# Filler products on TensorE, constants in two arrays, later one-hot rows and new instruction orders in an eight-core attention kernel

## The diff under test

TensorE gets filler products of 128x128 weights with 224 columns of a zero tile `idle`, whose results nobody reads (`busyh.n.k`: k of them into a spare part of `head_ps`; `busyz.k`: k into `out_unit`) or which add zero to an accumulation under way (`zero.n.h.k`). There are 78 of them at fixed places, 63 of the first two kinds and 15 of the third, the last at `zero.6.1.4`. The nine arrays of constants become two, `first` (128 x 419 floats) and `second`, each with one DMA on SyncE's queue: `first` behind the two halves of x of sample 0, `second` behind sample 1. The one-hot rows become steps of the order. The orders of all five engines are rewritten.

```diff
+    "PE":    busyh.0.11 onehot.0 onehot.1 mean.0 var.0 busyh.0.2 wide.0.0 bias.0 mean.1 busyh.0.2 wide.0.1 var.1
+        busyh.0.6 wide.1.0 busyh.0.1 bias.1 busyh.0.1 mean.2 busyh.0.2 var.2 wide.1.1 bias.2 busyh.0.1 heads.0
+        wide.2.0 mean.3 busyh.1.1 var.3 wide.2.1 bias.3 rmax.0 busyh.1.6 wide.3.0 busyh.1.2 heads.1 busyz.2
+        mean.4 sums.0 wide.3.1 var.4 rmax.1 busyz.3 wide.4.0 heads.2 sums.1 wide.4.1 rmax.2 busyz.5 sums.2
+        wide.5.0 heads.3 inv.0.0 busyz.5 rho.0.0 busyz.2 rmax.3 busyh.4.3 inv.0.1 busyh.4.3 heads.4 rho.0.1
...
+    "DVE":
+        stats.0 stats.1 mr.0 const.0 stats.2 cum.0.0 stats.3 cum.0.1 mr.1 ratio.0.0 stats.4 cum.1.0 mr.2
...
         def _(sp):
             for h, done in enumerate((x_first_half, x_loaded[0])):
                 sp.dma_start(half(xt[0], h), x_v[0, :, h * HALF:(h + 1) * HALF]).then_inc(done, 16)
+            sp.dma_start(early_sb[:, :], first).then_inc(early, 16)
             for n in range(1, N):
                 sp.dma_start(xt[n][:, :], x_v[n, :, :]).then_inc(x_loaded[n], 16)
-                if n == 2:
-                    for t, src in late_loads:
-                        sp.dma_start(t[:], src).then_inc(late, 16)
+                if n == 1:
+                    sp.dma_start(late_sb[:, :], second).then_inc(late, 16)
...
+            def busy_in_heads(n, times):
+                if n >= 2:
+                    pe.wait_ge(inv_done, n - 1)
+                    pe.wait_ge(u_first_done, n - 1)
+                for _ in range(times):
+                    one(head_ps[n % 2][:, BUSY_AT:BUSY_AT + BUSY], idle[:, 0:C], idle[:, :])
+
+            def busy_in_out(times):
+                for _ in range(times):
+                    one(out_unit[:, 0:BUSY], idle[:, 0:C], idle[:, :])
+
+            def add_zero(n, h, times):
+                for _ in range(times):
+                    nc.tensor.matmul(z_unit(n, h)[:, 0:BUSY], idle[:, 0:C], idle[:, :], start=False, stop=False,
                                      skip_group_check=True)
...
-            write_one_hot()
+            pe.wait_ge(idle_set, 1)
...
         def _(act):
-            for t, src in early_loads:
-                act.dma_start(t[:], src).then_inc(early, 16)
...
             def constants():
+                dve.memset(idle[:, :], 0.0).then_inc(idle_set, 1)
```

More of the change, by code:

```diff
@@ L17 @@
+import itertools
 from contextlib import ExitStack
@@ L43 @@
 MATRICES = ["ident", "same", "before", "shift"]
+EARLY_PARTS = [C, C, C, 3, 3 + SIXTEENTHS]
+LATE_PARTS = [C] * len(MATRICES) + [PER_QUARTER * ROWS, C, PER_QUARTER * C]
+EARLY_COLS, LATE_COLS = sum(EARLY_PARTS), sum(LATE_PARTS)
 Y_ON_DVE = [(7, 1)]
@@ L52 @@
 ONE_HOT_AT, P_AT, SMALL_AT = 480, 128, 240
+BUSY_AT, BUSY = 256, 224
 STATS = [(0, 1), (1, 2), (2, 4), (4, 6), (6, 8)]
@@ L58 @@
     "PE": """
[L59 to L68, removed]
+        busyh.0.11 onehot.0 onehot.1 mean.0 var.0 busyh.0.2 wide.0.0 bias.0 mean.1 busyh.0.2 wide.0.1 var.1
@@ new lines @@
+        busyh.0.6 wide.1.0 busyh.0.1 bias.1 busyh.0.1 mean.2 busyh.0.2 var.2 wide.1.1 bias.2 busyh.0.1 heads.0
+        wide.2.0 mean.3 busyh.1.1 var.3 wide.2.1 bias.3 rmax.0 busyh.1.6 wide.3.0 busyh.1.2 heads.1 busyz.2
+        mean.4 sums.0 wide.3.1 var.4 rmax.1 busyz.3 wide.4.0 heads.2 sums.1 wide.4.1 rmax.2 busyz.5 sums.2
+        wide.5.0 heads.3 inv.0.0 busyz.5 rho.0.0 busyz.2 rmax.3 busyh.4.3 inv.0.1 busyh.4.3 heads.4 rho.0.1
+        bias.4 rmax.4 sums.3 res.0.0 inv.1.0 proj.0.0 sums.4 rho.1.0 res.0.1 wide.5.1 inv.1.1 proj.0.1 rho.1.1
@@ new lines @@
+        wide.6.0 busyh.5.3 inv.2.0 res.1.0 rho.2.0 busyh.5.2 heads.5 zero.1.0.1 inv.2.1 rmax.5 proj.1.0 rho.2.1
+        wide.6.1 res.1.1 inv.3.0 proj.1.1 sums.5 wide.7.0 rho.3.0 res.2.0 proj.2.0 inv.3.1 wide.7.1 heads.6
+        res.2.1 proj.2.1 rmax.6 rho.3.1 res.3.0 inv.4.0 zero.3.0.3 sums.6 zero.3.0.1 heads.7 rho.4.0 proj.3.0
+        rmax.7 inv.4.1 res.3.1 rho.4.1 proj.3.1 sums.7 inv.5.0 res.4.0 rho.5.0 res.4.1 inv.5.1 proj.4.0 proj.4.1
+        rho.5.1 res.5.0 res.5.1 inv.6.0 zero.5.1.2 rho.6.0 zero.5.1.4 inv.6.1 proj.5.0 rho.6.1 proj.5.1 res.6.0
@@ L69 @@
+        inv.7.0 res.6.1 rho.7.0 zero.6.1.4 inv.7.1 proj.6.0 rho.7.1 proj.6.1 res.7.0 proj.7.0 res.7.1 proj.7.1
     """,
     "ACT": """
[L71 to L78, removed]
+        devsq.0 rstd.0 scalewa.0 biasw.0 cw.0.0 sq.0.0 devsq.1 sq.0.1 cw.0.1 rstd.1 lnc.0.0 scalewa.1 expc.0.0
@@ new lines @@
+        lnc.0.1 biasw.1 expc.0.1 sq.1.0 devsq.2 cw.1.0 rstd.2 scalewa.2 scalewa.3 sq.1.1 biasw.2 cw.1.1 sq.2.0
+        devsq.3 cw.2.0 rstd.3 lnc.1 sq.2.1 expc.1 cw.2.1 scalewa.4 scalewa.5 biasw.3 lnc.2 sq.3.0 expc.2 exph.0
+        cw.3.0 devsq.4 sq.3.1 rstd.4 cw.3.1 scalewa.6 scalewa.7 exph.1 sq.4.0 cw.4.0 lnc.3 expc.3 cw.4.1 exph.2
+        sq.4.1 cw.5.0 lnc.4 expc.4 lng.0.0 expg.0.0 exph.3 biasw.4 lng.0.1 expg.0.1 exph.4 sq.5.0 sq.5.1 cw.5.1
+        lnc.5 cw.6.0 expc.5 lng.1 expg.1 sq.6.0 exph.5 sq.6.1 lng.2 cw.6.1 expg.2 lnc.6 cw.7.0 expc.6 sq.7.0
@@ L79 @@
+        sq.7.1 cw.7.1 lnc.7.0 expc.7.0 lnc.7.1 expc.7.1 lng.3 exph.6 expg.3 exph.7 lng.4 expg.4 lng.5 expg.5
+        lng.6 expg.6 lng.7.0 expg.7.0 lng.7.1 expg.7.1
     """,
     "DVE": """
-        stats.0 mr.0 stats.1 stats.2 mr.1 cum.0.0 const.0 cum.0.1 ratio.0.0 stats.3 ratio.0.1 cum.1.0 stats.4
-        max.0 cum.1.1 maxs.0 mr.2 stats.5 maxh.0 stats.6 ebias.0 ratio.1 cum.2.0 rsum.0 cum.2.1 p.0 max.1 d.0
-        maxs.1 u.0 mr.3 ru.0 maxh.1 invrow.0 ebias.1 stats.7 ratio.2 cum.3.0 max.2 rsum.1 maxs.2 p.1 mr.4
@@ new lines @@
+        ratio.0.1 stats.5 max.0 cum.1.1 cum.2.0 mr.3 maxs.0 stats.6 maxh.0 cum.2.1 ebias.0 ratio.1 stats.7
+        ratio.2 rsum.0 max.1 p.0 maxs.1 d.0 cum.3.0 u.0 maxh.1 ru.0 ebias.1 invrow.0 cum.3.1 max.2 rsum.1 maxs.2
+        p.1 cum.4.0 maxh.2 d.1 ebias.2 u.1 ratio.3 ru.1 rsum.2 invrow.1 p.2 cum.4.1 d.2 b.0.0 u.2 max.3 ru.2
+        maxs.3 invrow.2 scan.0.0 maxh.3 ratio.4 b.0.1 ebias.3 mr.4 max.4 maxs.4 scan.0.1 rsum.3 maxh.4 p.3
+        ebias.4 d.3 u.3 b.1.0 ru.3 final.0.0 invrow.3 scan.1.0 cum.5.0 rsum.4 b.1.1 cum.5.1 scan.1.1 final.0.1
@@ new lines @@
+        b.2.0 p.4 ratio.5 scan.2.0 max.5 d.4 maxs.5 b.2.1 u.4 maxh.5 ru.4 ebias.5 final.1.0 scan.2.1 cum.6.0
+        invrow.4 cum.6.1 b.3.0 rsum.5 final.1.1 p.5 scan.3.0 d.5 ratio.6 final.2.0 cum.7.0 max.6 cum.7.1 maxs.6
+        b.3.1 final.2.1 maxh.6 scan.3.1 ebias.6 u.5 ratio.7.0 ru.5 ratio.7.1 rsum.6 invrow.5 p.6 b.4.0 d.6 max.7
+        u.6 maxs.7 scan.4.0 final.3.0 maxh.7 b.4.1 ebias.7 ru.6 invrow.6 scan.4.1 final.3.1 rsum.7 b.5.0 p.7 d.7
+        scan.5.0 u.7 ru.7 b.5.1 invrow.7 final.4.0 final.4.1 scan.5.1 b.6.0 scan.6.0 b.6.1 final.5.0 scan.6.1
@@ L93 @@
+        final.5.1 b.7.0 scan.7.0 b.7.1 final.6.0 scan.7.1 final.6.1 y.7.1 final.7.0 final.7.1
     """,
     "POOL": """
[L95 to L98, removed]
+        rstd1.0 resid.0 biaso.0 rstd1.1 resid.1 biaso.1 rstd1.2 biaso.2 resid.2 resid.3 rstd1.3 biaso.3 resid.4
@@ L99 @@
+        resid.5 rstd1.4 resid.6 resid.7 rhorow.0 rest.0 lo.0 rhorow.1 rest.1 lo.1 rhorow.2 rest.2 lo.2 y.0.0
+        biaso.4 y.0.1 rhorow.3 rest.3 lo.3 y.1.0 y.1.1 rhorow.4 rest.4 lo.4 y.2.0 y.2.1 rhorow.5 y.3.0 rest.5
+        y.3.1 lo.5 rhorow.6 rest.6 lo.6 y.4.0 y.4.1 rhorow.7 rest.7 lo.7 y.5.0 y.5.1 y.6.0 y.6.1 y.7.0
     """,
     "SP": """
-        out.0.0 out.0.1 out.0.2 stack.0 out.1.0 out.1.1 out.1.2 stack.1 out.2.0 out.2.1 out.2.2 stack.2 store.0
-        out.3.0 out.3.1 out.3.2 stack.3 out.4.0 out.4.1 out.4.2 stack.4 store.1 out.5.0 out.5.1 out.5.2 stack.5
@@ L103 @@
-        store.2 out.6.0 out.6.1 store.3 out.6.2 stack.6 out.7.0 out.7.1 store.4 out.7.2 stack.7 store.5 store.6
+        out.0.0 out.0.1 out.0.2 stack.0 out.1.0 out.1.1 out.1.2 out.2.0 stack.1 out.2.1 out.2.2 stack.2 out.3.0
+        out.3.1 out.3.2 stack.3 store.0 out.4.0 out.4.1 store.1 out.4.2 stack.4 store.2 out.5.0 out.5.1 out.5.2
+        stack.5 out.6.0 out.6.1 store.3 out.6.2 stack.6 out.7.0 store.4 out.7.1 out.7.2 stack.7 store.5 store.6
         storeh.7.0 storeh.7.1
@@ L124, in half_before, with spans @@
     return (n - 1, h if n > LEFT_UNIT_FROM else 1)
+def spans(widths):
+    ends = list(itertools.accumulate(widths))
+    return [(hi - w, hi) for w, hi in zip(widths, ends)]
 def pieces(lo, hi):
@@ L140, in steps_of, with conv_preact @@
         yield step, tuple(int(i) for i in at.split("."))
-def conv_preact(nc, x, wa_t, wp_t, chan, rows, group, mats, sel, pick, bounce, out):
+def conv_preact(nc, x, first, second, bounce, out):
     f32, bf16 = mybir.dt.float32, mybir.dt.bfloat16
@@ L162, in conv_preact @@
         cum = [cum_ring[n % CUM_RING] for n in range(N)]
[L165 to L173, removed]
+        early_sb, late_sb = sb("early_sb", [C, EARLY_COLS]), sb("late_sb", [C, LATE_COLS])
+        group_mean, group_dev, wa_sb, chan_sb, rows_sb = (early_sb[:, lo:hi] for lo, hi in spans(EARLY_PARTS))
+        *mats_sb, pick_sb, wp_sb, sel_f = (late_sb[:, lo:hi] for lo, hi in spans(LATE_PARTS))
+        mat = dict(zip(MATRICES, mats_sb))
```

(46 more changed lines are left out.)

## What the kernel has to compute

```python
# x: (64, 128, 64, 25); a sample is 128 channels x 1600 positions; 8 heads of 16 channels
def conv(x, Wa, ba, Wp, bp, temp, denom_bias):           # x here is group_norm(x), 32 groups
    w = einsum('nctv,oc->notv', x, Wa) + ba              # 128x128 product per sample
    w_sq = w * w
    denom = maximum(cumsum(w_sq, positions), 1e-12)
    tmp = sum(w_sq / denom + denom_bias, channels of the head) * temp
    Pi = softmax(tmp, positions)
    dots = cumsum(w_sq * Pi, positions) / (cumsum(Pi, positions) + 1e-8)
    y = -(w * Pi) / (1 + dots)
    return relu(einsum('nctv,oc->notv', y, Wp) + bp + x)
out = x + conv(group_norm(x), ...)
```

## The kernel as it stood

| what | value |
|---|---|
| time, median of 3 | 196.76 us |
| the profiled execution: its own time / span of its slowest core, 4 | 196.32 us / 194.8 us |
| spans of the cores | 185.4 (core 5) to 194.8 us (core 4) |
| mean granted TensorE clock | core 4: 0.841; core 5: 0.914 |
| busy share, core 4 | PE 70%, DVE 74%, ACT 46%, POOL 27% |
| chain that ended last, by engine | PE 48%, DVE 19%, issue 15%, DMA 7%, ACT 7% |
| landing of the early constants after issue | group 5.6, wa 7.5, chan 10.4, rows 13.8 us |

### One profiled run, no edit

The page is one execution under the profiler, slowest core; times in us unless marked ns, Lnnn a source line. Parts: engine busy times, 40 slices in busy tenths (PEclk is TensorE's granted clock), DMA queues, the critical chain, the costliest instruction groups (busy, mean ns, idle before and its releaser), DMA issues.

```text
span 194.8 us, 2965 instructions; the slowest of 8 cores (185.4 to 194.8 us)
## 1 busy us (share of the span) xinstructions
PE 136.3 (70%) x858; PEld 87.7 (45%) x858; DVE 144.2 (74%) x230; ACT 89.2 (46%) x117; POOL 52.9 (27%) x61
## 2 busy tenths in 40 slices
PE   0005785397498698656997597989568889586891
PEld 0005562254375474434654655445336545353540
DVE  0300657987957937998999998589987999777772
ACT  2000257635738446857447723963670060606330
POOL 0000023002004105226300675354007237251900
PEclk9999999855555558995799757699979999999999
DMA  4899950000000220013304003143330063524044
GB/s 118 215 286 339 348 202 0 2 2 0 3 0 0 63 66 0 17 50 96 89 8 168 26 23 94 53 146 122 94 147 21 4 212 99 199 81 172 0 168 168
DMA packets 7791, 19.00 MB, mean 98 GB/s; under 512 B 896, under 2 KB 4480, under 8 KB 7776
## 3 DMA queue, kind: packets, MB, share of 16 engines
q1 hardware_dynamic: 7200, 18.61, 28.8%
q10 hardware_dynamic: 576, 0.21, 0.6%
HBM read 9.81 MB, written 9.01 MB: 97 GB/s over the span
## 4 chain that ended last, share of the span: by engine, by line
PE 48%; DVE 19%; issue 15%; DMA 7%; ACT 7%; ACTq 1%; DVEq 1%
PE w_unit L361 15%; DVE g L732 7%; PE out_unit L444 7%; DMA rows<-in_rows 7%; PE out_unit L435 5%; PE scan_unit L401 5%; DVE w L740 4%; PE head_ps L377 4%; PE head_ps L318 3%; PE out_unit L318 2%; DVE g L724 2%; PE w_unit L435 2%; PE out_unit L343 1%; ACT w L498 1%; ACT g L492 1%
## 5 line engine op out<-in xcount | busy, mean ns | idle before, releaser
L361 PE MATMUL w_unit<-x,wa_scaled 128*128 128x512 f32 (+1 forms) x64 | 38.4, 740 | 7.4 <-ACT w L498 3.9
L587 POOL TENSOR_TENSOR w<-w,g 128x799 f32<-128x799 f32 (+1 forms) x15 | 28.0, 1881 | 34.4 <-ACT g L523 34.4
L732 DVE TENSOR_TENSOR_SCAN g<-scan_unit,g 128x800 f32<-128x800 f32 x16 | 29.5, 1844 | 5.9 <-PE scan_unit L401 5.9
L401 PE MATMUL scan_unit<-stack,sel 96*128 96x100 bf16 (+2 forms) x288 | 19.2, 213 | 15.2 <-DVE g L732 9.0
L401 PEld LDWEIGHTS scan_unit<-stack,sel 96*128 96x128 bf16 x288 | 15.8, 103 | 22.9 <-issue 20.7
L361 PEld LDWEIGHTS w_unit<-x,wa_scaled 128*128 128x128 f32 x64 | 15.6, 269 | 20.9 <-issue 20.9
L498 ACT ACTIVATE w<-w_unit,bias_w 128x800 f32<-128x800 f32 x16 | 14.8, 924 | 21.8 <-PE w_unit L361 21.8
L435 PE MATMUL out_unit<-x,residual 128*128 128x512 f32 (+2 forms) x48 | 21.1, 566 | 3.5 <-DVE w L740 2.5
L519 ACT ACTIVATE g<-g 128x1600 f32<-128x1600 f32 (+2 forms) x10 | 12.7, 1269 | 23.4 <-DVE g L732 23.4
L444 PE MATMUL out_unit<-w,wp_neg 128*128 128x512 f32 (+2 forms) x48 | 21.5, 575 | 0.0
L492 ACT ACTIVATE g<-w_unit,bias_w 128x800 f32<-128x800 f32 x16 | 14.8, 924 | 13.8 <-PE w_unit L361 7.2
(11 more groups left out here) (65 smaller groups left out, 184.8 us busy)
## 6 DMA issues: line engine op xcount, KB each, us to landing
x<-in_x SPq DMA_DIRECT2D x7, 800.0 KB, 14.7
out<-w SPq DMA_DIRECT2D x7, 800.0 KB, 3.4
bounce<-parts SPq DMA_DIRECT2D x24, 100.0 KB
stack<-bounce SPq DMA_DIRECT2D x8, 300.0 KB, 2.8
x<-in_x SPq DMA_DIRECT2D x2, 400.0 KB, 6.3
out<-w SPq DMA_DIRECT2D x1, 400.5 KB, 2.4
out<-w SPq DMA_DIRECT2D x1, 399.5 KB, 2.3
mats<-in_mats SPq DMA_DIRECT2D x1, 256.0 KB, 11.5
```

What stands on the lines that cost most here:

```text
L361: last = nc.tensor.matmul(w_unit[:, lo:hi], wa_scaled[n][:, :], xt[n][:, h * HALF + lo:h * HALF + hi], start=True, stop=True)
L401: last = nc.tensor.matmul(scan_unit[:, lo:hi], sel_sb[:, q, :], row, start=True, stop=True, skip_group_check=True)
L587: pool.tensor_tensor(cut(wt[n], h), cut(wt[n], h), cut(gt[n], h), ALU.mult).then_inc(y_done, 1)
L732: dve.tensor_tensor_scan(half(gt[n], h), scan_unit[:, 0:HALF], half(gt[n], h), gt[n][:, HALF - 1:HALF] if h else 1.0, ALU.mult, ALU.add).t ...
```

## Timing with the edit

The edit saved 10.8% of the run time.

The kernel after took 174.61 us (median of four runs, 174.0 to 175.05), the kernel before on the same chip 196.63 us: a ratio of 0.892, 95% interval 0.881 to 0.904. Times are medians, with the range of the runs behind them, since single runs of the kernels without wide fillers spread by up to 6 us.

What follows compares the result with a forecast made beforehand. The prediction took the late start of the first mean and TensorE at 1.2 GHz from about 39 to 76 us as the bounds: 196.8 - 6 (start) - 7 (clock) - 1 (later stretches) = 182.8 us, range 176.5 to 189.5.

Steps and rivals of the forecast that it cites:

- The start: Before the first mean: constants arriving earlier start it at about 12 us instead of 18.09, minus 6 us at the end.
- The clock: TensorE at 1.2 GHz on core 4, about 39 to 76 us: fillers raise the pace, 7 of 10 us kept.
- six halves of the product with Wa: On the chain between 38 and 75 us: each 1.4 us shorter at the higher clock, worth 8.4 us.
- three sums over heads: The three `heads` products in the slow-clock stretch: worth some 2 us more at the higher clock.
- The discount for the fillers' own time: On TensorE: 78 fillers of about 0.44 us make 34 us, partly ahead of real work, set against the clock gain.
- soon takes over as the limit: VectorE, 144 us busy, becomes the limit once TensorE speeds up; set against the 10 us clock gain, 7 kept.
- The 1 us for later stretches: Stretches after about 76 us, already 75 to 99% full clock, give 1 us.
- Core 5 as a measure: Core 5, clock 0.914 against core 4's 0.841, ended 9.4 us earlier, taken as fitting the clock gain's size.
- The rival: Fillers fail to hold the clock, take 0.88 us each and delay products: 10 us lost, 6 won, 201 us; slower 0.05.

## Afterwards

### Why the prediction was right in its direction and too small

**The main cause.** The change took 22 us off, 196.6 to 174.6, because the filler products bring TensorE to 2.4 GHz and, but for single lapses, hold it there: of the sixteen halves of the product with Wa on a core, five to eight took 3.0 us instead of 1.58 before, and none or one after. With the 78 fillers left out and all else of the change kept, the kernel took 194.5 us; with the same fillers cut from 224 columns to 8, 194.9 us; with only the 13 ahead of the first product with Wa, 192.1. The second share is the start: with the old eight DMAs of constants put back into the changed kernel it took 183.1 us, so the earlier constants are worth 8.4 us. The two shares add to more than 22 since the new orders without fillers do harm: loads and new orders took 194.5 us, loads with the old orders 188.2. (In the experiments the kernel before took 195.6 to 196.0 us; 1 us between such times means little.)

**The start: right, a little small.** The prediction read, on the slowest core, that the statistics of sample 0 were ready at 10.3 us and the first mean began at 18.1, put the arrival of the first array at 10 to 11.5 us and the mean at 12, and took 6 us. The array was there by 8.4 us and the mean began at 9.3. That is ahead of the 10.3 us that the prediction took as given, since on that core x of sample 0 had been late as well: its two halves landed 6.3 us after issue (median), on the slowest core after the change 4.7, and the statistics were ready at 8.6. Four of the cores had them at 8.5 to 9.0 us before the change already. The loads alone, in the old kernel, took the time from 195.6 to 188.2 us. Most of the gain reaches the end.

**The clock: right mechanism, mis-sized term; this is the step that failed.** The prediction gave the clock 8 us, 7 up to 76 us and 1 behind it. It took the stretch at 1.2 GHz to be 39 to 76 us, as the recorded clock has it, counted six halves of the product with Wa on the chain at 1.4 us each and three sums over heads, 10 us, and then kept 7. Measured, the fillers are worth 9.6 us in the old orders (188.2 to 178.6 with the loads already changed, 62 fillers placed by hand) and 19.9 us in the new ones (194.5 to 174.6). So the term was small by 2 us in one case and by 12 in the other, and a sum of separate terms has no place for the difference: fillers and new orders are worth more together than apart. Three things were missed in the term itself:

- The record is no proof of pace. In the kernel before, the halves at 22 and 27 us took 3.01 us each, just like those at 1.2 GHz, while the granted clock reads 1.00. These two count too: eight slow halves on this core at 1.4 us make 11.4 us, not 8.4. In the changed kernel without fillers each half on the slowest core is slow up to 48.8 us under a recorded 1.00. The low pace began with TensorE's first product, which the timeline showed before the change was run. The Trainium skill, page "TensorE: Matmul & The Clock Gate", section "What's actually happening", says that the default state is the throttled one and that activity releases it; the first halves of 3.0 us in every run here without wide fillers agree. The Trainium skill, page "TensorE: Matmul & The Clock Gate", section "Seeing it yourself", warns that the clock events of a trace have been seen to be unreliable; the 3.01 us products under a recorded 1.00 agree.
- The discount for the fillers' own time was too large. The prediction charged 78 fillers of 0.44 us against the gain, as being "partly ahead of real work". TensorE's busy time rose by only 9.3 us, 136.3 to 145.6, because the real products shrank (those with Wa from 38.4 to 26.8 us), and the fillers stand in gaps where TensorE waits anyway. The 9.6 and 19.9 us are what is left with their own time already paid.
- The argument that VectorE, with 144 us busy, "soon takes over as the limit" was used to shrink the gain. It did take over, at 47.1 of 50 us busy from 20 to 70 us and 57.7 of 60 from 70 to 130, but in the kernel before it had been idle for 12 and 8 us in these two stretches of the slowest core, 5 and 7 of them directly for TensorE, and the rest of the waits mostly for ScalarE, which itself works on TensorE's results. An engine at 144 of 195 us leaves that much room. The 1 us for later stretches was small for the slowest core, where VectorE was busy for 5.8 us more from 70 to 130 us; on six of the other cores there was nothing left to gain there (57.8 to 58.0 of 60 us busy before).

**Core 5 as a measure: misleading.** The prediction found its size confirmed since core 5, with a clock of 0.914, ended 9.4 us before core 4 with 0.841. But the two cores did not differ by the clock alone: the first mean began at 15.46 us on core 5 and at 18.09 on core 4, which is 2.6 of the 9.4 us. And the slow first products were on all eight cores; on core 5 too the first four halves of the product with Wa, from 19 to 38 us, took 3.0 us each. The best core of before was no picture of a kernel at full pace. After the change the cores record 0.970 to 0.990 and end within 2.4 us of each other.

**The orders: not in the sum.** They were counted neither for nor against, without a reason. Without fillers they cost 6.3 us (188.2 to 194.5; 6.6 in the mean span of the eight cores). With fillers they gain at most 4 (178.6 to 174.6, intervals of the ratios 0.895 to 0.931 and 0.881 to 0.904; 2 in the mean span), and a part of that can be the 16 fillers more and their places: one core of the kernel with old orders kept a clock of 0.979 and ended at 171.4 us, as the cores of the changed kernel do. How this last part divides, and whether the orders gain anything, stays open. That the new orders lose where the pace is low is measured; which of their waits costs the 6.3 us was not tried.

**The rival.** The way to 201 us, fillers that do not hold the clock and delay real work at 0.88 us each, did not come. The nearest to it was the kernel with 8-column fillers, which did not hold the clock and took 194.9 us: the added instructions cost nothing visible against the 194.5 us without any. Wide fillers that fail to hold the clock were not seen as a whole; the 13 at the start, alone, cost nothing on balance either (192.1 us).

### What to carry to other kernels

Where TensorE has gaps on the path, read its pace from the length of one product that recurs, from the first one on, and not from the clock row; if it is the slow one of two lengths, count every such product on the chain and the wait of all other engines behind it. Filler products in the gaps, wide ones, all along the stretch and not only at its head, can then be worth 5 to 10% of the time, as here; try them before new orders, and tune orders only with them in place, since the orders of this change gained at most 4 us with the fillers and lost 6 without them. A constant that lands late at the start costs most of its delay in a kernel that is one long chain (here 7.4 of 8.5 us and 8.4 of 10). Where the time is that of the slowest core, look at all cores: 5 of the 21 us were the spread between them.

### What was not expected of the hardware

- The granted clock read 1.00 up to 50 us into an execution while TensorE's products took nearly twice their fast length (3.01 against 1.58 us for 800 columns in float32); in these traces the record tells the level only from its first change on.
- The busy share on the page did not tell the two levels apart: with fillers of 8 columns TensorE was busy for 85% of the span and seven of sixteen halves on the slowest core ran slow, with fillers of 224 columns for 84% and none took 3.0 us. The fillers were all zeros in both.
- Once reached, the level was lost with only short idle times before: with fillers at the start only, TensorE did a half in 1.58 us at 12.4 us, then sat idle for 0.6 and 1.3 us around small products, and the next half, from 16.6 us, took 2.20 us and the one behind it 3.01, with the recorded clock at 0.68 from 16 to 20 us and 0.50 from 20 to 24.
